# Squares of the first feed-forward's gelu summed by TensorE, the others by GpSimd; block 0's attention in another order

**Trace summary.** The page is one execution under the profiler, slowest core; times in us unless marked ns, Lnnn a source line. Parts: engine busy times, 40 slices in busy tenths (PEclk is TensorE's granted clock), DMA queues, the critical chain, the costliest instruction groups (busy, mean ns, idle before and its releaser), DMA issues.

```text
span 4320.3 us, 84144 instructions; the slowest of 8 cores (4309.6 to 4320.3 us)
## 1 busy us (share of the span) xinstructions
PE 4176.7 (97%) x34982; PEld 3598.4 (83%) x34982; DVE 2406.4 (56%) x3029; ACT 1320.2 (31%) x2061; POOL 2.3 (0%) x17
## 2 busy tenths in 40 slices
PE   3789999999999999999999999999999999999999
PEld 2667788888888888888888888888888888888878
DVE  6767655455555555655556555555555556555462
ACT  3641333232232322333232232322333222232312
POOL 0000000000000000000000000000000000000000
PEclk9899999999999999999999999999999999999999
DMA  7510000000000000000000000000000000000000
GB/s 233 185 60 1 1 30 1 30 1 24 8 1 31 1 30 1 1 30 1 30 1 20 12 1 30 1 30 1 1 30 1 30 1 15 16 2 21 1 11 11
DMA packets 54794, 101.86 MB, mean 24 GB/s; under 512 B 1168, under 2 KB 50320, under 8 KB 51856
## 3 DMA queue, kind: packets, MB, share of 16 engines
q1 hardware_dynamic: 54416, 96.47, 7.0%
HBM read 79.69 MB, written 16.78 MB: 22 GB/s over the span
## 4 chain that ended last, share of the span: by engine, by line
PE 82%; issue 6%; DVE 5%; ACT 4%; DMA 2%; SPq 0%; DVEq 0%; ACTq 0%; another core or an unknown queue 0%
PE bank L1205 19%; PE bank L1206 19%; PE bank L1184 16%; PE bank L1185 16%; PE bank L1234 5%; PE bank L1262 5%; DVE g_l L410 2%; ACT g L950 1%; DMA up<-wupP 1%; PE bank L1152 1%; ACT g_h L954 1%; PE bank L1246 1%; ACT g L929 1%; ACT L950 1%; DMA dn<-wdnP 0%
## 5 line engine op out<-in xcount | busy, mean ns | idle before, releaser
L1184 PE MATMUL bank<-xn_h,w8u 128*128 128x256 bf16 x8192 | 1815.4, 274 | 40.6 <-ACT g_h L954 26.4
L1185 PE MATMUL bank<-xn_l,w8u 128*128 128x256 bf16 x8192 | 1815.1, 274 | 0.0
L1205 PE MATMUL bank<-g_h,w8d 128*128 128x256 bf16 x8192 | 1802.6, 273 | 12.0 <-DVE w8d L322 4.7
L1206 PE MATMUL bank<-g_l,w8d 128*128 128x256 bf16 x8192 | 1802.5, 273 | 0.0
L1184 PEld LDWEIGHTS bank<-xn_h,w8u 128*128 128x128 fp8e4 x8192 | 806.0, 98 | 147.5 <-issue 49.2
L1205 PEld LDWEIGHTS bank<-g_h,w8d 128*128 128x128 fp8e4 x8192 | 803.2, 98 | 114.5 <-issue 19.5
L1206 PEld LDWEIGHTS bank<-g_l,w8d 128*128 128x128 fp8e4 x8192 | 803.2, 98 | 112.2 <-issue 9.6
L1185 PEld LDWEIGHTS bank<-xn_l,w8u 128*128 128x128 fp8e4 x8192 | 805.9, 98 | 107.5 <-issue 0.7
L410 DVE TENSOR_TENSOR g_l<-g,g_h 128x512 bf16<-128x512 f32 x512 | 352.4, 688 | 626.6 <-ACT g_h L954 626.4
L421 DVE TENSOR_TENSOR acc<-acc,g 128x512 f32<-128x512 f32 x480 | 332.1, 692 | 425.0 <-ACT g L929 425.0
L929 ACT ACTIVATE g<-g 128x512 f32<-128x512 f32 x512 | 323.3, 631 | 702.8 <-DVE g_l L410 702.8
(11 more groups left out here) (169 smaller groups left out, 2008.3 us busy)
## 6 DMA issues: line engine op xcount, KB each, us to landing
dn<-wdnP SPq DMA_DIRECT2D x12, 2048.0 KB, 11.0
cb<-xT SPq DMA_DIRECT2D x16, 1024.0 KB, 9.5
up<-wupP SPq DMA_DIRECT2D x8, 2048.0 KB, 34.8
X<-xT SPq DMA_DIRECT2D x16, 1024.0 KB, 6.8
out<-X SPq DMA_DIRECT2D x15, 1024.0 KB, 5.1
gsT<-guidT SPq DMA_DIRECT2D x1, 2048.0 KB, 9.6
gd<-guid SPq DMA_DIRECT2D x1, 2048.0 KB, 10.1
out<-X SPq DMA_DIRECT2D x4, 256.0 KB, 2.2
```

Source lines behind the costliest of these rows:

```text
L1184: e.matmul(out, w, xn_h[:, t * B:(t + 1) * B], start=(t == 0), stop=False)
L1185: inst = e.matmul(out, w, xn_l[:, t * B:(t + 1) * B], start=False, stop=(t == DT - 1))
L1205: e.matmul(out, w, g_h[:, ft, :], start=(ft == 0), stop=False)
L1206: inst = e.matmul(out, w, g_l[:, ft, :], start=False, stop=(ft == FT - 1))
```

**Old kernel.**

| | before |
|---|---|
| time, median of 3 (us) | 4319.94 |
| profiled execution, its own time (us) | 4321.88 |
| its span, slowest core (us) | 4320.3 |
| spans of the 8 cores (us) | 4309.6 to 4320.3 |
| granted TensorE clock, mean of a core | 0.992 to 0.994 |
| TensorE busy (us) | 4176.7 (97%) |
| VectorE busy (us) | 2406.4 (56%) |
| ScalarE busy (us) | 1320.2 (31%) |
| GpSimd busy (us) | 2.3, 17 instructions |
| TensorE busy, 0 to 60 us / 60 to 130 / 130 to 160 | 2.38 / 47.32 / 19.89 |
| TensorE busy, 160 to 190 / 190 to 250 / 250 to 330 | 24.09 / 52.56 / 70.32 |
| TensorE busy, 330 to 380 / 380 to 480 | 46.97 / 91.26 |
| TensorE busy, 1000 to 2000 / 2000 to 3000 | 997.68 / 997.48 |

**Reference program.**

```python
def ternary_linear(x, w):                      # w_up 4096x1024, w_down 1024x4096
    alpha = mean(abs(w))
    w_t = sign(w) * (abs(w) > 0.5 * alpha)
    rms = sqrt(sum(x * x, -1)) / sqrt(d)       # over 1024, or over the 4096 gelu outputs
    return (x / (rms + 1e-8)) @ w_t.T
def ffn(x):
    return ternary_linear(gelu(ternary_linear(x, w_up)), w_down)

x = x + 0.5 * ffn(layernorm(x))
x = x + attn(layernorm(x), guidance)           # guidance 512x1024
x = x + 0.5 * ffn(layernorm(x))

def attn(e, g):
    diffs = e[1:] - e[:-1]                     # row pos sees the 8 diffs before it
    w = minimum(pos, 8)                        # rows 1..7 see fewer, with other weights:
    pos_weights = 0.1 + 0.9 * j / maximum(w - 1, 1)      # j = 0..w-1
    mag = norm(windows); normed = windows / mag
    combined = pos_weights * tanh(2 * mag)
    influence = softmax(2 * cos(normed, g)) @ g
    return sum((0.6 * normed + 0.4 * influence) * combined) / sum(combined)
```

**Change tried.** The squares of pass 0 are no longer added on VectorE: TensorE multiplies each pair of squares by `ones` into the bank that holds the sums, in the pair after next. In passes 1 to 31 GpSimd does the adds that VectorE did. The weights of the first eight rows, 28 steps for the window and 28 for its weight sum, become a table `cmat` (made by GpSimd at the start), a product and a reduction. The down weights are loaded again into other buffers, and made ternary in another order against the row norm and the outputs. In block 0's attention the softmax moves behind the pairs, and the influence products are issued in one go; the influence of the last block, two statistics products of block 2 and two norms move as well.

```diff
-        return (SIM[0], SIM[1], IB, SIM[0])[q] if b == 0 else (IB, SIM[0], SIM[1], IB)[q]
-    FIRST = 29
+        if b == 0:
+            return (SIM[0], SIM[1], M[0], M[1])[q]
+        return (IB, SIM[0], SIM[1], M[0] if b == NB - 1 else IB)[q]
+    FIRST = 2
+    AGAIN = {4: 0, 5: 1, 6: 3, 7: 0}
...
@@ sync_prog
         for g in (4, 5):
             e.wait_ge(s_td, g - 3)
-            e.dma_start(out=dn[g - 4], in_=rows(wdn_hbm, g)).then_inc(s_wr[g], 16)
+            e.dma_start(out=dn[AGAIN[g]], in_=rows(wdn_hbm, g)).then_inc(s_wr[g], 16)
...
         for g in (6, 7):
-            e.wait_ge(s_td, g - 1)
-            e.dma_start(out=dn[g - 6], in_=rows(wdn_hbm, g)).then_inc(s_wr[g], 16)
+            e.wait_ge(s_td, g - 2)
+            e.dma_start(out=dn[AGAIN[g]], in_=rows(wdn_hbm, g)).then_inc(s_wr[g], 16)
@@ gpsimd_prog
+        for p in range(8):
+            for j in range(1, p + 1):
+                e.memset(cmat[:, 8 * p + j:8 * p + j + 1], 0.1 + 0.9 * (j - 1) / max(p - 1, 1)).then_inc(s_cmat, 1)
+            if p < 7:
+                e.memset(cmat[:, 9 * p + (p > 0):8 * p + 9], 0.0).then_inc(s_cmat, 1)
+        def ffn_add(f, p):
+            k = 16 * f + p
+            g = g32[p % 2]
+            e.wait_ge(s_gsqr, k + 1)
+            if p == 0:
+                wait(e, s_ssq, f)
+                e.tensor_copy(acc, g).then_inc(s_acc, 1)
+            else:
+                e.wait_ge(s_acc, k - 1)
+                e.tensor_add(acc, acc, g).then_inc(s_acc, 1)
+        for f in range(1, 2 * NB):
+            for p in range(NP):
+                ffn_add(f, p)
@@ vector_prog
-        def ffn_add(f, p):
...
         def ffn_pair(f, p):
             ffn_low(f, p)
-            ffn_add(f, p)
@@ at_first_window (and the same in at_weights for iw)
-            e.memset(u[:, :, 0:8], 0.0).then_inc(s_ie, 1)
-            for p in range(1, 8):
-                for j in range(1, p + 1):
...
-                    e.scalar_tensor_tensor(u[:, :, p:p + 1], y[:, :, 7 + j:8 + j], 0.6 * c, u[:, :, p:p + 1],
-                                           ALU.mult, ALU.add).then_inc(s_ie, 1)
+            for t in range(DT):
+                prod = P[0][:, 64 * t:64 * t + 64].rearrange("q (p j) -> q p j", p=8)
+                step = e.scalar_tensor_tensor(prod, y[:, t, 7:15].unsqueeze(1).to_broadcast([128, 8, 8]), 0.6,
+                                              cmat.rearrange("q (p j) -> q p j", p=8), ALU.mult, ALU.mult)
...
+            for t in range(DT):
+                step = e.tensor_reduce(u[:, t, 0:8], P[0][:, 64 * t:64 * t + 64].rearrange("q (p j) -> q p j", p=8),
+                                       AX.X, ALU.add)
@@ pass 0 on VectorE, and the down weights behind it
-            ffn_add(0, p)
...
         ternary_down(1)
-        n1_var(1)
         ternary_down(2)
         ternary_down(3)
+        n1_var(1)
         ffn_scale(0)
+        ternary_down(4)
         ffn_out(0, 0, X[0], (s_res[0], 16))
+        ternary_down(5)
+        ffn_out(0, 1, X[0], None)
+        ternary_down(6)
+        ternary_down(7)
         n1_scale(1)
-        ternary_down(4)
-        ternary_down(5)
-        ternary_down(6)
-        ffn_out(0, 1, X[0], None)
-        ternary_down(7)
@@ pass 1 on VectorE (na_scale, na_rows, na_steps of block 0 one pair sooner)
             if p == 11:
                 at_columns(0)
+            if p == 12:
                 at_max(0, 0)
                 at_max(0, 1)
-            if p == 12:
                 at_alpha(0)
             if p == 13:
                 at_weighted(0)
-                at_beta(0, 0)
-                at_beta(0, 1)
...
-            ffn_add(1, p)
-        at_window(0, (4, 5))
+        at_beta(0, 0)
+        at_beta(0, 1)
+        at_window(0, (4,))
         q_carry(0)
+        at_window(0, (5,))
...
         at_first_window()
         at_weights(0)
-        at_out(0, 0)
-        at_out(0, 1)
-        at_out(0, 2)
+        for q in range(NQ):
+            at_out(0, q)
         ffn_out(1, 1, X[1], None)
-        at_out(0, 3)
...
+        n1_scale(2)
@@ ScalarE
-            wait(e, s_acc, k - 1)
+            if k == 17:
+                e.wait_ge(s_ssq, 1)
+            else:
+                wait(e, s_acc, k - 1 if k < 17 else k - 2)
             e.activation(g32[p % 2], M[p % 2], AF.Gelu).then_inc(s_gelu, 1)
@@ ScalarE, pass 0
             ffn_gelu(0, p)
             if p:
+                ffn_square(0, p - 1)
                 abs_sum_down(p - 1)
-            ffn_square(0, p)
+        ffn_square(0, NP - 1)
@@ ScalarE, pass 1
-            if p == 12:
-                softmax_exp(0, 0)
-                softmax_exp(0, 1)
+        softmax_exp(0, 0)
+        softmax_exp(0, 1)
@@ TensorE, ffn_pair
             for h in range(2):
+                if f == 0 and h and p >= 2:
+                    square_part(p - 2)
@@ TensorE, ffn_quarter
-                if t == 0:
-                    e.wait_ge(s_acc, 16 * f + 16)
...
+                if t == 0 and f == 0:
+                    square_part(NP - 2)
+                    square_part(NP - 1)
+                elif t == 0:
+                    e.wait_ge(s_acc, 16 * f + 15)
...
+        def square_part(p):
+            e.wait_ge(s_gsqr, p + 1)
+            for h in range(2):
+                inst = e.matmul(IB[:, 0:B], ones, g32[p % 2][:, h * B:(h + 1) * B], start=(p + h == 0),
+                                stop=(p == NP - 1 and h == 1))
+            inst.then_inc(s_acc if p < NP - 1 else s_ssq, 1)
@@ TensorE, block 0's attention beside the quarters of pass 1
         ffn_quarter(1, 0, (1,))
-        influence(0, 0)
-        influence(0, 1)
-        influence(0, 2)
+        for q in range(NQ):
+            influence(0, q)
         ffn_quarter(1, 1)
         ffn_quarter(1, 2, (0,))
-        influence(0, 3)
-        ffn_quarter(1, 2, (1,))
         n2_mean(0)
         n1_mean(2)
-        ffn_quarter(1, 3, (0,))
+        ffn_quarter(1, 2, (1,))
         n2_var(0)
-        ffn_quarter(1, 3, (1,))
+        ffn_quarter(1, 3)
+        n1_var(2)
@@ TensorE, last block
-                influence(b, 0)
-                influence(b, 1)
-                influence(b, 2)
+                for q in range(NQ):
+                    influence(b, q)
                 ffn_quarter(f, 2, (0,))
-                influence(b, 3)
+                n2_mean(b)
                 ffn_quarter(f, 2, (1,))
-                n2_mean(b)
-                ffn_quarter(f, 3, (0,))
                 n2_var(b)
-                ffn_quarter(f, 3, (1,))
+                ffn_quarter(f, 3)
```

More of the change, by code:

```diff
@@ L103, in build @@
     s8 = sb("s8", 8, F32)
+    cmat = sb("cmat", 64, F32)
     eps5 = sb("eps5", 1, F32)
@@ L124, in build @@
     M, O, ST, SIM, IB = bank[0:2], bank[2:4], bank[4], bank[5:7], bank[7]
+    CMAT = 35
     NC = 135
     def inf(b, q):
-        return (SIM[0], SIM[1], IB, SIM[0])[q] if b == 0 else (IB, SIM[0], SIM[1], IB)[q]
-    FIRST = 29
+        if b == 0:
+            return (SIM[0], SIM[1], M[0], M[1])[q]
+        return (IB, SIM[0], SIM[1], M[0] if b == NB - 1 else IB)[q]
+    FIRST = 2
     def sem(name):
         return nc.alloc_semaphore(name)
+    s_cmat = sem("first_weights_made")
     s_const, s_band = sem("constants_made"), sem("bands_masked")
@@ L215, in sync_prog @@
         for g in (6, 7):
-            e.wait_ge(s_td, g - 1)
-            e.dma_start(out=dn[g - 6], in_=rows(wdn_hbm, g)).then_inc(s_wr[g], 16)
-        e.wait_ge(s_td, 7)
+            e.wait_ge(s_td, g - 2)
+            e.dma_start(out=dn[AGAIN[g]], in_=rows(wdn_hbm, g)).then_inc(s_wr[g], 16)
+        e.wait_ge(s_td, 8)
         e.dma_start(out=gsT, in_=guidT_hbm.rearrange("(t p) g -> p t g", p=128)).then_inc(s_guidT, 16)
-        e.wait_ge(s_td, 8)
         e.wait_ge(s_gs, 2)
@@ L362, in ternary_down @@
             e.wait_ge(s_sd, t)
-            by_signs(dn[t if t < 4 else t % 2], w8d[:, t:t + 1, :], sgd[t % 3], s_td)
+            by_signs(dn[t if t < 4 else AGAIN[t]], w8d[:, t:t + 1, :], sgd[t % 3], s_td)
         UP_SUM = {0: 0, 1: 8, 3: 16, 4: 24, 6: 32, 7: 40}
@@ L611, in at_first_window @@
             e.wait_ge(s_u, 8)
-            e.memset(u[:, :, 0:8], 0.0).then_inc(s_ie, 1)
-            n = 1
-            for p in range(1, 8):
-                for j in range(1, p + 1):
-                    c = 0.1 + 0.9 * (j - 1) / max(p - 1, 1)
-                    e.wait_ge(s_ie, n)
-                    e.scalar_tensor_tensor(u[:, :, p:p + 1], y[:, :, 7 + j:8 + j], 0.6 * c, u[:, :, p:p + 1],
-                                           ALU.mult, ALU.add).then_inc(s_ie, 1)
-                    n += 1
-            return n
+            e.wait_ge(s_cmat, CMAT)
+            e.wait_ge(s_qt, 2)
+            for t in range(DT):
+                prod = P[0][:, 64 * t:64 * t + 64].rearrange("q (p j) -> q p j", p=8)
+                step = e.scalar_tensor_tensor(prod, y[:, t, 7:15].unsqueeze(1).to_broadcast([128, 8, 8]), 0.6,
+                                              cmat.rearrange("q (p j) -> q p j", p=8), ALU.mult, ALU.mult)
```

(61 more changed lines are left out.)

**After the run.** Run time went down by 1.2%.

The changed kernel takes 0.9882 of the time of the one before (95% interval 0.9865 to 0.9900): from 4319.9 us that is 4269 us, 51 us or 1.2% less. Some executions of either kernel ran with one die at a lower clock and up to a fifth longer; all comparisons leave those out, which leaves one experiment with a single execution, compared by the spans of its cores, and another with four cores of its profile. The forecast was 4300 us with a range of 4284 to 4320: the direction held, the size was two and a half times what I forecast.

What follows compares the result with a forecast made beforehand. The prediction took TensorE to bound the kernel, busy 4176.7 of 4320.3 us. Its terms, 2 + 4 + 10 + 5 + 1, gave 22 us less; with some taken off it forecast 4300 us, range 4284 to 4320.

Steps and rivals of the forecast that it cites:

- the sum of gains: Whole kernel: 2 + 4 + 10 + 5 + 1 = 22 us less, forecast as about 20 us or 0.5% less.
- the end of block 15: Last part of the kernel: the change there may give 1 us.
- the first feed-forward's pairs: Pass 0: 30 more `ones` products add 7 us on TensorE, 11 us leave VectorE, about 2 us left over.
- the down weights: Between the feed-forwards: ternary before the row norm, two sooner; 4 us from waits for the threshold and for weights.
- the second feed-forward with block 0's attention: Fewer adds, softmax behind the pairs and fewer dependent steps take 10 us from waits for gelu, X and `acc`.
- later waits: After 480 us: 15 waits for `acc` go, as GpSimd's add ends inside the first down tile; 5 us less.
- the squares could give little behind 480 us: After 480 us TensorE idles only 18 us, so squares leaving VectorE give little, however much VectorE time they free.
- A deduction "for reordered waits that meet again": Whole kernel: some taken off the 22 us sum for reordered waits that meet again, giving about 20 us.
- The rival, GpSimd and VectorE holding each other up: Gelu-to-add chain passes two pairs' 7 us; 0.2 us lost in each of 496 pairs, 4420 us; slower by over 2%: 0.03.

**Why the prediction had the direction and missed the size.**

The kernel became 51 us faster (ratio 0.9882, 0.9865 to 0.9900), where 20 us were forecast. The step that failed is the sum of gains: every term of it was too small, by ratio most of all the end of block 15, and it had no term for matmuls at 1.2 GHz. The terms were 2 us for the first feed-forward's pairs, 4 for the down weights, 10 for the second feed-forward with block 0's attention, 5 for later waits and 1 for the end of block 15; the stages measured 3.7, 6.9, 18, 12.9 and 7.5 us. The main cause is the order of work: with every add of squares back on VectorE and only the new order and the weight table kept, the median core still takes 4279.4 us, against 4314.0 before and 4266.3 with the whole change, so order and table are worth 34.6 of 47.7 us and the adds 13.1. Between executions the median core of one kernel moves by up to 4 us, so these are 28 to 35 and 12 to 20 us. Order and table act where VectorE or ScalarE made TensorE wait, at the start and in the last block; the adds act most in passes 3 to 29 (13.7 us with all of them back). The spacing of TensorE's matmuls shows both halves of the gain: waits fell from 74.7 to 29.0 us, and the extra time of matmuls at 1.2 GHz from 19.9 to 6.8 us, while f32 products took 11.9 us more.

Point by point:

- **"30 more products on TensorE, about 7 us; net 2 us better": net right, both terms missized.** The product's price was taken as 231.0 us over 1024 entries, but one f32 product of the program makes two entries in the trace (32 products of the squares are `x64`), so one takes 0.43 us and 30 take 13 us: the f32 time in pass 0's pairs rose from 5.7 to 18.8 us. Waits there fell from 25.1 to 13.2 us, 11.9 less, and the time lost at 1.2 GHz by 3.7 us. A pair took 5.9 us before, not the "about 5" of the forecast. With the squares back on VectorE these pairs took 93.3 us against 90.8 with them on TensorE: about 2.5 us gained.
- **Down weights, 4 us: short, and in part from another wait.** Pass 0's quarters went from 68.5 to 61.6 us, and with the old order of the down weights back they took 67.5 again: 5.9 us, 1.8 of them clock. But the forecast took its 4 us from the waits for the threshold and for weights. With the old order back the wait for the threshold stayed at 4.8 us and a wait for X of 5.2 us came back; the threshold's fall from 8.1 to 4.8 us came with the squares that left VectorE in pass 0, as with all adds on VectorE it was 8.0 us.
- **Second feed-forward and block 0's attention, 10 us: too small.** The two passes up to the end of pass 2's pairs took 237.6 us and now take 219.3, 18 us less. The table alone is worth 8.9 us: with the 56 steps back, pass 1's quarters took 92.5 us instead of 83.6. Moving the softmax, the maxima and betas behind the pairs, and the norm rows one pair ahead, gains 8.6 to 10.5 us in the pairs and gives 7 back in the quarters. Keeping block 2's norm out of pass 2 is worth 2.4 us. Of the other 7 us of pass 2's pairs, 4.0 are matmuls at 1.2 GHz by their spacing: some 2.3 right behind the 4.1 us wait for normalised rows ahead of the pass, the rest behind later waits for the gelu (granted clock 0.50 from 437.8 to 441.2 us). The remaining 3 us are waits whose cause stays open. Which part of the reordering removed the 4.1 us wait was not isolated; with all adds back on VectorE it stayed away.
- **Later waits for `acc`, 5 us: the cause right, the size under half.** With the adds of passes 1 to 31 back on VectorE, passes 3 to 29 took 12.9 us more. The quarters of each even pass lose 0.5 us, which is the counted wait, and its pairs another 0.4 us, at least in part at the products of the row statistics, whose sums VectorE makes between the adds. Pieces of 0.2 to 0.5 us of it stood in the trace under other names ("issue", `sq`). The forecast also held that the squares could give little behind 480 us, as TensorE idled only 18 us there. From pass 3 to the end the kernel gained 21 us; of it 2.7 us were matmuls at 1.2 GHz, which count as busy.
- **End of block 15, 1 us: the step furthest off.** It was worth 7.5 us: quarters of pass 30 from 93.2 to 88.4, pairs of pass 31 from 58.8 to 56.0. With the last block's old order back they took 92.7 and 58.7 us, so 7.0 of it is the order. The 4.1 us wait for the last pass's rows was there to be read, and I summed only the waits for `acc` behind 480 us.
- **A deduction "for reordered waits that meet again": wrong sign.** The stages gained more than the named waits, as a wait also costs through the clock. In the kernel before, 4.07 us without work ahead of pass 2 were followed by 4.6 us at a granted clock of 0.50, in which 22 matmuls ran where 42 would have. Taken over the kernel this second bill was 19.9 us and is now 6.8. The Trainium skill, in "TensorE: Matmul & The Clock Gate", section "What's actually happening", says that the throttled state is the default and that activity releases it. The trace agrees, with 0.50 behind the wait and 1.00 from 414 us on.
- **The rival, GpSimd and VectorE holding each other up for 100 us more: did not happen, though the mechanism is real.** GpSimd's add took 1.41 us on average, near the 1.5 assumed. `g_l` took 0.688 us on average before and 0.788 after, and the 93 of 512 that took over 0.8 us all overlapped an add on GpSimd. The chain of gelu, high, low, square and add had room for it: TensorE's waits behind 480 us came to 1.2 us in all.

**What to carry to other kernels.**

Price a wait of the busiest engine with the stretch at low clock behind it, and sum all waits of a stretch, not only those that the change names. Work that leaves a loaded engine helps only where that engine is what is waited for at that moment; here the order of what is left, with the weight table, was worth more than the adds, some 30 of 48 us. Before using a group's mean as the price of an operation, divide its count by the operations that the source issues: here an f32 product counts twice (32 products of squares are 64 entries).

**What the runs showed of the hardware.**

GpSimd's add of two 128x512 f32 tiles takes 1.26 us by itself, 1.8 times VectorE's 0.69. The Trainium skill has 1.96 times for 2048 columns, in "GPSIMD Engine Reference", section "Elementwise — side-by-side cycle accounting"; no run here has that width. Beside VectorE's two-input operations both stretch. The timeline of GpSimd and then of VectorE in the changed kernel, pass 4:

```profile
696.71 1.27 POOL L301 TENSOR_TENSOR acc<-acc,g 128x512 f32<-128x512 f32 x1 [4.45 <-ACT g L941]
699.55 2.40 POOL L301 TENSOR_TENSOR acc<-acc,g 128x512 f32<-128x512 f32 x1 [1.58 <-ACT g L941]
703.42 2.75 POOL L301 TENSOR_TENSOR acc<-acc,g 128x512 f32<-128x512 f32 x1 [1.48 <-ACT g L941]
```

```profile
698.54 2.29 DVE L530 TENSOR_TENSOR ln<-ln,sB 128x2048 f32<-128x2048 f32 x1
700.74 1.75 DVE L438 TENSOR_TENSOR g_l<-g,g_h 128x512 bf16<-128x512 f32 x1
...
702.77 2.29 DVE L539 TENSOR_TENSOR dl<-ln 128x2048 f32<-128x2048 f32 x1
704.97 1.76 DVE L438 TENSOR_TENSOR g_l<-g,g_h 128x512 bf16<-128x512 f32 x1
```

The add issued under the 2.29 us operation takes 2.40 us, 1.1 us more than alone; the `g_l` behind that operation takes 1.75 us, 1.06 more than its 0.69. That fits two engines that take turns, a whole operation at a time. The Trainium skill ("SBUF — State Buffer", section "Who interferes with whom") says that a VectorE instruction with two SBUF inputs contends with a GpSimd instruction that reads SBUF. The trace agrees, with 1.75 against 0.69 us. It cost TensorE little in passes 3 to 29: they took 3489.6 us, with 4.0 us of waits by the spacings, against 3502.5 and 15.0 before. In pass 1's pairs the kernels with the adds on VectorE took 76.1 us and those with them on GpSimd 76.7 at best, which may be this; it was not isolated.
